# Vision tower on one core: two pixel buffers, squares in halves, side pixels written in runs of tokens, and new orders of the engines

**Profile.** The page is one execution under the profiler, slowest core; times in us unless marked ns, Lnnn a source line. Parts: engine busy times, 40 slices in busy tenths (PEclk is TensorE's granted clock), DMA queues, the critical chain, the costliest instruction groups (busy, mean ns, idle before and its releaser), DMA issues.

```text
span 5181.6 us, 100532 instructions
## 1 busy us (share of the span) xinstructions
PE 4400.9 (85%) x27908; PEld 3483.7 (67%) x27908; DVE 4744.8 (92%) x23859; ACT 3406.9 (66%) x9197; POOL 2880.5 (56%) x4987
## 2 busy tenths in 40 slices
PE   5788888888898888898888888888988888988885
PEld 4667667667676666676676676676766666766763
DVE  3799999999999999999999999999999999999996
ACT  3666666666666666666666666666676666666663
POOL 3555555555555565556565555555555555565653
PEclk8889898889898899898898998898988898988986
DMA  3110110110111111101101101101101101111100
GB/s 82 19 22 12 21 22 12 22 22 12 22 19 15 22 19 14 22 13 20 22 13 20 22 13 21 22 12 22 22 12 22 22 12 22 15 19 22 16 8 4
DMA packets 164396, 99.41 MB, mean 19 GB/s; under 512 B 62642, under 2 KB 163356, under 8 KB 163612
## 3 DMA queue, kind: packets, MB, share of 16 engines
q1 hardware_dynamic: 163836, 92.98, 14.1%
HBM read 82.51 MB, written 9.63 MB: 18 GB/s over the span
## 4 chain that ended last, share of the span: by engine, by line
PE 52%; ACT 18%; POOL 10%; DMA 9%; SPq 5%; issue 3%; DVE 3%; POOLq 0%; ACTq 0%; DVEq 0%
PE TOKB L360 17%; DMA xw<-in_x 9%; PE PROJ L408 7%; ACT x_side L781 5%; PE PROJ L398 5%; SPq L301 5%; ACT x_side L788 3%; PE PTB L504 3%; ACT xw L773 3%; POOL xq L1174 2%; PE S L463 2%; PE AVB L521 2%; ACT x_side L793 2%; ACT xq L800 2%; DVE sc L1465 2%
## 5 line engine op out<-in xcount | busy, mean ns | idle before, releaser
L1465 DVE MATCH_REPLACE8 sc<-m,sc 128x196 f32<-128x196 f32 x7104 | 2376.3, 338 | 0.0
L1461 DVE MAX8 m<-sc 128x8 f32<-128x196 f32 x7104 | 2160.0, 342 | 82.2 <-ACT xs L867 62.6
L1249 POOL TENSOR_TENSOR rv<-rs,mone 128x2 f32<-128x2 f32 (+1 forms) x608 | 423.1, 696 | 1374.7 <-ACT z L875 1374.6
L360 PE MATMUL TOKB<-w_tok,xw 128*98 128x193 f32 x3072 | 727.9, 395 | 432.2 <-issue 219.4
L360 PEld LDWEIGHTS TOKB<-w_tok,xw 128*98 128x98 f32 x3072 | 636.1, 261 | 504.7 <-issue 261.8
L1241 POOL TENSOR_TENSOR xs<-xs,se 128x392 f32<-128x392 f32 x576 | 607.0, 1056 | 286.2 <-ACT xs L864 180.3
L875 ACT ACTIVATE z<-z,mn 128x196 f32<-128x196 f32 x1184 | 535.1, 458 | 93.2 <-DVE mn L1476 91.3
L398 PE MATMUL PROJ<-xnT,w_qkv 96*128 96x196 f32 x3072 | 581.8, 333 | 3.8 <-ACT xnT L829 3.4
L360 PE MATMUL TOKB<-w_tok,x_side 128*98 128x193 f32 x3072 | 556.0, 326 | 0.0
L1252 POOL TENSOR_SCALAR z<-z,rv 128x196 f32<-128x196 f32 x1184 | 505.3, 439 | 60.8
L398 PEld LDWEIGHTS PROJ<-xnT,w_qkv 96*128 96x128 f32 x3072 | 509.1, 191 | 13.9 <-issue 8.8
(11 more groups left out here) (182 smaller groups left out, 7555.2 us busy)
## 6 DMA issues: line engine op xcount, KB each, us to landing
xw<-in_x SPq DMA_DIRECT2D x384, 182.0 KB
out_tokens<-o SPq DMA_DIRECT2D x64, 147.0 KB
xw<-in_x SPq DMA_DIRECT2D x384, 7.0 KB
w_tok<-in_wcorner SPq DMA_DIRECT2D x1, 2304.0 KB
ql<-qT SPq DMA_DIRECT2D x128, 6.0 KB, 1.9
w_qkv<-in_wqkv SPq DMA_DIRECT2D x1, 1728.0 KB
xq<-in_wcenter SPq DMA_DIRECT2D x1, 1152.0 KB
qT<-in_wqt SPq DMA_DIRECT2D x1, 576.0 KB
```

Of the source, the lines that this page charges most:

```text
L360: mm(tok_view[:, ic, 0:DIM + 1], toks, w_tok[:, i, :], start=(i == 0), stop=(i == STEPS - 1))
L1249: step(P.tensor_tensor(rv[i][:, 0:cols], rs[i][:, 0:cols], mone[:, 0:cols], ALU.pow), 1)
L1461: V.max(top[:, t, :], sc[i][:, j, :]).then_inc(steps, 1)
L1465: V.match_replace(out=sc[i][:, j, :], in_to_replace=top[:, t, :], in_values=sc[i][:, j, :], imm_value=-BIG).then_inc(steps, 1)
```

**Timings so far.**

| what | value |
|---|---|
| time, median of 3 runs | 5185.16 us (5181.37 to 5188.61) |
| profiled execution, own time | 5183.41 us |
| its span in the trace | 5181.6 us |
| TensorE busy | 4400.9 us (85%) |
| VectorE busy | 4744.8 us (92%) |
| ScalarE busy | 3406.9 us (66%) |
| GpSimd busy | 2880.5 us (56%) |
| mean granted TensorE clock | 0.894 |
| MAX8, MATCH_REPLACE8 | 7104 each, 342 and 338 ns |

**Task.**

```python
parts = [x] + [_shift2d(x, HALF * s[2], HALF * s[0]) for s in shifts]   # x and four shifts by 8 pixels
patches = jnp.concatenate(parts, axis=1)...                             # 16x16 patches, 5*3 channels: [B, 196, 3840]
h = ((patches - mu) * rsqrt(var + 1e-5) * gamma + beta) @ W.T + b       # [64, 196, 192]
a = layernorm(h)
dots = q @ k.T * scale; se = dots.mean(over heads); dots[diagonal] = -inf
dots = where(in top 147 of the row, dots, -inf) + se
h = h + softmax(dots) @ v @ w_out + b_out
Xn = l2_normalize(layernorm(h))
logits = einsum('bmd,dnp->bmnp', Xn, slots)       # 32 slots; D: softmax over tokens, C: over slots
h = h + combine(C, up(gelu(down(D.T @ Xn))))
```

**Change tried.** There are two pixel buffers, used in turn, each with a semaphore of its own; `xq` holds half an image, so that squares and sums come in two halves. The load of image n waits for the readers of image n - 2 instead of n - 1, and is issued one image earlier in the list. Since the side pixels still have one buffer, `side_left` and `pack_side` now wait for the products of the image before. The four kinds of side copies are written in runs of 13 tokens, with ScalarE's reads at a stride of 16 numbers instead of its writes. All engines but VectorE and SyncE get new orders in `pair` and in the lists ahead of it; the lines of `pair` below are those around the logits, old and new.

```diff
-        xw = sb("xw", [128, GRID, IMG])
-        xq = sb("xq", [128, GRID * NBLK, HALF])
+        xw = [sb(f"xw{i}", [128, GRID, IMG]) for i in range(2)]
+        xq = sb("xq", [KWIN, GRID * NBLK // 2, HALF])
...
             def reload(n):
-                sp.wait_ge(tok_mm, n)
-                sp.wait_ge(squared, n)
-                sp.wait_ge(sides, n)
+                if n < 2:
+                    sp.wait_ge(init_pool, 3)
+                else:
+                    sp.wait_ge(tok_mm, n - 1)
+                    sp.wait_ge(squared, 2 * (n - 1))
+                    sp.wait_ge(sides, n - 1)
                 load(n)
...
             reload(1)
+            reload(2)
             spread_q(0)
             for b in range(B):
-                reload(b + 2)
+                reload(b + 3)
...
             def side_left(n):
-                act.wait_ge(x_in, (n + 1) * 16 * XDMAS)
-                nc.scalar.copy(xs_[0:KWIN, 0:HALF, :, 1:GRID].rearrange("k t a w -> k a w t"), own[0:KWIN, :, 0:GRID - 1, HALF:PATCH])
+                act.wait_ge(x_in[n % 2], (n // 2 + 1) * 16 * XDMAS)
+                if not zero(n):
+                    act.wait_ge(tok_mm, n)
+                nc.scalar.copy(xs_[0:KWIN, 0:HALF, :, 1:GRID],
+                               own[n % 2][0:KWIN, :, 0:GRID - 1, HALF:PATCH].rearrange("k a w t -> k t a w"))
...
-            def square(n):
-                act.wait_ge(x_in, (n + 1) * 16 * XDMAS)
-                if not zero(n):
-                    act.wait_ge(q8_sums, n)
-                A(xq[0:KWIN].rearrange("p a b -> p (a b)"), xw[0:KWIN].rearrange("p a b -> p (a b)"),
+            def square(n, part):
+                act.wait_ge(x_in[n % 2], (n // 2 + 1) * 16 * XDMAS)
+                if not (zero(n) and part == 0):
+                    act.wait_ge(sq_step, n * SQ_STEPS + 4 * part)
+                h0, h1 = part * (GRID // 2), (part + 1) * (GRID // 2)
+                A(xq[:].rearrange("p a b -> p (a b)"), xw[n % 2][0:KWIN, h0:h1, :].rearrange("p a b -> p (a b)"),
                   ACT.Square).then_inc(squared, 1)
...
         # TensorE, pair(b), first image
                 qk(b + 1, 3)
-                turn_xf(b - 1)
+                slot_logits(b - 1)
                 qk(b + 1, 4)
-                turn_probs(b, 3)
+                turn_probs(b, 4)
                 qk(b + 1, 5)
-                slot_logits(b - 1)
-                turn_probs(b, 4)
...
         # ScalarE, pair(b), first image: pixels two images ahead become three
-                pack_own(b + 2)
-                side_left(b + 2)
-                pack_side(b + 2)
...
-                square(b + 2)
+                pack_own(b + 3)
+                square(b + 3, 0)
...
         # GpSimd, pair(b), first image
                 normalise(b, 2)
-                sums4(b + 2, 0)
                 norm2(b - 1)
                 normalise(b, 3)
-                sums4(b + 2, 1)
+                add_mean(b, 6)
+                sums4(b + 3, 0, 0)
...
         # TensorE, ahead of the first pair
             qk(0, 1)
-            scores01(0, 0)
             qk(0, 2)
...
             spread_mean(0)
+            scores01(0, 0)
```

More of the change, by code:

```diff
@@ L64 @@
 SUM_ROWS = GRID * NBLK // 4
+SQ_STEPS = 8
 XDMAS = 4 * CH
@@ L233, in tower @@
         init_pool, init_dve, init_act, init_pe = sem("init_pool"), sem("init_dve"), sem("init_act"), sem("init_pe")
-        x_in = sem("x_in")
+        x_in = [sem(f"x_in{i}") for i in range(2)]
         packed, squared, q8_sums, sides = sem("packed"), sem("squared"), sem("q8_sums"), sem("sides")
@@ L295, in load @@
                     for dst, src in (
[L296 to L299, removed]
+                        (xw[n % 2][r:r + PATCH, 1:GRID, :], inner),
+                        (xw[n % 2][r + PATCH:r + WIN, 0:GRID - 1, :], inner),
+                        (xw[n % 2][r + HALF:r + PATCH, 0, :], x[n, c, 0:HALF, :]),
+                        (xw[n % 2][r + PATCH:r + PATCH + HALF, GRID - 1, :], x[n, c, IMG - HALF:IMG, :]),
                     ):
-                        sp.dma_start(dst, src).then_inc(x_in, 16)
+                        sp.dma_start(dst, src).then_inc(x_in[n % 2], 16)
             @existing
@@ L613, in pair @@
             def pair(b):
+                up(b - 2)
+                tokens(b + 1, 40, 44)
+                combine(b - 2)
+                turn_probs(b - 1, 8)
                 scores01(b, 3)
-                tokens(b + 1, 40, 44)
-                turn_probs(b - 1, 8)
+                attend(b - 1, 2)
                 tokens(b + 1, 44, 48)
-                attend(b - 1, 2)
-                mean_squares(b + 1)
                 out_proj(b - 1, 0)
                 turn_probs(b, 0)
+                mean_squares(b + 1)
@@ L623, in pair @@
                 scores2(b, 5)
                 out_proj(b - 1, 1)
-                scores01(b, 6)
-                turn_tokens(b + 1)
                 tokens(b + 2, 0, 4)
                 turn_probs(b, 1)
+                scores01(b, 6)
                 tokens(b + 2, 4, 16)
+                turn_tokens(b + 1)
+                tokens(b + 2, 16, 20)
+                turn_probs(b, 2)
+                tokens(b + 2, 20, 24)
                 qk(b + 1, 0)
-                turn_probs(b, 2)
+                scores2(b, 8)
@@ L643, in pair @@
                 mean_left(b + 1)
-                scores2(b, 8)
+                tokens(b + 2, 24, 28)
                 mean_scores(b + 1)
-                scores01(b + 1, 0)
-                tokens(b + 2, 24, 28)
+                turn_probs(b, 5)
+                tokens(b + 2, 28, 32)
+                turn_cd(b - 1)
                 spread_mean(b + 1)
-                turn_probs(b, 5)
+                tokens(b + 2, 32, 36)
+                mix(b - 1)
                 scores_left(b + 1)
-                turn_cd(b - 1)
@@ L664, in pair @@
                 scores2(b + 1, 2)
-                tokens(b + 2, 36, 48)
+                vv(b + 1, 3)
+                tokens(b + 2, 44, 48)
                 mean_squares(b + 2)
@@ L670, in pair @@
                 attend(b, 0)
+                tokens(b + 3, 0, 4)
+                turn_probs(b + 1, 0)
                 attend(b, 1)
                 scores2(b + 1, 5)
-                turn_probs(b + 1, 0)
-                tokens(b + 3, 0, 4)
+                tokens(b + 3, 4, 8)
                 attend(b, 2)
+                tokens(b + 3, 8, 12)
                 turn_tokens(b + 2)
-                tokens(b + 3, 4, 12)
-                out_proj(b, 0)
+                scores01(b + 1, 6)
                 turn_probs(b + 1, 1)
                 qk(b + 2, 0)
-                scores01(b + 1, 6)
+                out_proj(b, 0)
                 qk(b + 2, 1)
-                out_proj(b, 1)
                 turn_probs(b + 1, 2)
@@ L686, in pair @@
                 attend(b + 1, 0)
+                out_proj(b, 1)
                 qk(b + 2, 3)
+                turn_probs(b + 1, 3)
+                qk(b + 2, 4)
                 tokens(b + 3, 12, 16)
-                qk(b + 2, 4)
-                turn_probs(b + 1, 3)
                 qk(b + 2, 5)
@@ L711, in pair @@
                 vv(b + 2, 1)
+                turn_cd(b)
                 tokens(b + 3, 32, 36)
-                up(b)
+                mix(b)
                 vv(b + 2, 2)
-                combine(b)
+                down(b)
                 turn_probs(b + 1, 7)
@@ L750, in _ @@
             mean_left(0)
-            scores2(0, 2)
             mean_scores(0)
             spread_mean(0)
-            for u in range(4):
-                vv(0, u)
+            scores01(0, 0)
+            vv(0, 0)
+            vv(0, 1)
+            vv(0, 2)
+            vv(0, 3)
+            scores2(0, 2)
             tokens(1, 0, 40)
@@ L764, in _ @@
             A = nc.scalar.activation
-            own = xw[:].rearrange("k a (w t) -> k a w t", t=PATCH)
+            own = [t[:].rearrange("k a (w t) -> k a w t", t=PATCH) for t in xw]
             @existing
             def pack_own(n):
-                act.wait_ge(x_in, (n + 1) * 16 * XDMAS)
+                act.wait_ge(x_in[n % 2], (n // 2 + 1) * 16 * XDMAS)
                 for c in range(CH):
-                    last = nc.scalar.copy(own[KWIN:128, :, :, c * QCOL:(c + 1) * QCOL],
-                                          own[c * WIN:(c + 1) * WIN, :, :, INNER_STEPS:PATCH])
+                    last = nc.scalar.copy(own[n % 2][KWIN:128, :, :, c * QCOL:(c + 1) * QCOL],
+                                          own[n % 2][c * WIN:(c + 1) * WIN, :, :, INNER_STEPS:PATCH])
                 last.then_inc(packed, 1)
@@ L778, in pack_side @@
             def pack_side(n):
+                if not zero(n):
+                    act.wait_ge(tok_mm, n)
                 for c in range(CH):
-                    nc.scalar.copy(xs_[KWIN:128, c * QCOL:(c + 1) * QCOL, :, 0:GRID - 1].rearrange("k t a w -> k a w t"),
-                                   own[c * WIN:(c + 1) * WIN, :, 1:GRID, QCOL:HALF])
```

(217 more changed lines are left out.)

97 lines of the change are left out of this document (39 added, 58 removed).

**Effect.** The edit saved 3.9% of the run time.

The changed kernel takes 4981.88 us (4978.49 to 4984.96, 4 runs) against 5183.85 us before: ratio 0.961, interval 0.959 to 0.963, about 202 us less. The forecast of 4915 us was 67 us too low, inside its range of 4885 to 5030.

A forecast was written before the change was run, and what follows sets the result against it. The prediction took VectorE to bound the kernel, with one wait for the logits to remove: 5185 - 280 (waits) + 10 (start) = 4915 us, between 4885 and 5030.

The forecast's parts named there:

- VectorE bounds the kernel, but does not run without a break.: In the middle: VectorE is busy 75.5 us of 80 us an image; the missing 4.5 us are one wait at slot_max.
- The logits are late because the pixels are.: Chain from an image's load over side copies, squares, sums and norm2 to the logits, 46 us after the load began.
- Norm2 ahead of the sums, the logits two projections earlier.: New list orders: norm2 first in the first image of a pair, slot_logits two projections earlier; no size of their own given.
- So the 279.9 us should go nearly whole.: VectorE's slot_max waits in 61 images, 4.6 us each, would nearly vanish; if a third stays, about 5010 us.
- VectorE's own instructions do not change.: VectorE's list: the change leaves its instructions alone, 75.5 us an image; TensorE's 69.2 us still fits under that.
- I estimate 10 us lost: At the start: first scores come after the remaining projections, where VectorE already stands 62.6 us; 10 us lost.
- Shorter side copies only relieve ScalarE, which is off the path.: ScalarE's side copies: their shortening was to relieve only that engine; no gain in time was counted for it.
- The way to the other side: Single side-pixel buffer delays copies; if TensorE stands 0.4 us an image longer, about 5210 us; slower was given 0.05.
- The sum: Whole kernel: 5185 us less 280 of slot_max waits plus 10 lost at the start gives 4915 us.

**Why the prediction was nearly right, and which step failed.**

**The main cause.** Loading an image ahead, which the second buffer allows, is what made the kernel faster. With the new buffers and the old lists of the engines it took 4990.6 us against 5185.0 before; with only the load held back to its old place on top of that, 5184.8. So 194 of the 202 us hang on the load, at least in the old lists. In the new lists a held load was not tried: ScalarE's list there has the packing of image b + 3 ahead of work that TensorE needs to finish image b + 2, so by the lists both would wait for ever.

**"VectorE bounds the kernel, but does not run without a break."** This names the wrong engine for before. VectorE was 92% busy and yet had 3% of the chain that ended last; the chain was a round, from the load over the copies, the squares, the sums and the products to the next load. The place where VectorE stood was slot_max, the step that takes the maxima of the expert logits. When slot_max was moved 4.8 us later in VectorE's list, the kernel before took 5185.5 us, as ever, and part of the idle time went to other waits. What was right is the floor: an image could not take less than the 75.5 us of VectorE's own work, with its operations as dear as they were. So the idle time bounded the gain, but whether the round would get that short was not worked out; only TensorE's 69.2 us of work were set against it. With the old lists on the new buffers VectorE still stood 200.4 us at slot_max, 3 us an image, and only with the new lists and slot_max two rounds later in odd images did it not stand at all in 1280 us of the middle. That the forecast came as near as 67 us is in part luck.

**"The logits are late because the pixels are."** Right for the time, by the two runs on the load above. For the wait itself only in part: with the load out of the way and the old lists, 200.4 of 307.2 us at slot_max stayed, and nearly all the rest of those 194 us was in VectorE's busy time, 4662.1 us against 4744.8.

**Norm2 ahead of the sums, the logits two projections earlier.** The new lists did shorten the wait at slot_max, 200.4 us with the old lists on the new buffers, 92.1 with the new ones. The time moved by 9 us only (4990.6 and 4981.9, ratios to before with intervals that overlap). VectorE's account shows where the rest went: the last operation of each selection, which adds two tiles, has 95 us more busy time with the new lists (513.8 against 419.1), as dear again as in the kernel before (501.8). This was not foreseen. What the old lists would give with slot_max later was not tried.

**"So the 279.9 us should go nearly whole."** These were VectorE's waits at slot_max in all images but the last. This is the step that failed: 63 us stayed, 2.0 us in each odd image. They are a matter of the logits against a fixed place in VectorE's list: with slot_max two rounds later in odd images the wait was gone and the kernel took 4878.1 us. The trace shows TensorE late there, behind 7 us of side copies that ScalarE makes ahead of the last probabilities; it stands 5.6 us for them, and does the next products at half speed:

```profile
2613.36 0.60 PE L509 MATMUL PTB<-idf,z 128*98 128x128 f32 x4
2619.57 0.64 PE L509 MATMUL PTB<-idf,z 128*98 128x128 f32 x2 [5.61 <-ACT pT L911]
2622.06 2.91 PE L526 MATMUL AVB<-pT,v 98*64 98x196 f32 x16 [1.85 <-issue]
```

That the logits are late by these copies is argued, not shown: moved behind the probabilities they held the next scores and projections instead, and the kernel took 5183.5 us.

**"VectorE's own instructions do not change."** They do not, but their time does: 7.5 us more busy time in the changed kernel, and between 4631 and 4752 us over the runs with the same instructions. The last operation of a selection takes 345 to 350 ns on average where nothing of GpSimd overlaps it, and longer beside GpSimd's additions of two large tiles: its mean is 469 ns in the changed kernel and 363 with most of these additions replaced by fills, where the kernel took 4904.1 us. The Trainium skill, page "SBUF — State Buffer", section "Who interferes with whom", says that an instruction of VectorE with two inputs in SBUF contends with one of GpSimd that reads SBUF, but not with one that only writes it. The traces agree on both: 0.34 to 0.36 us beside a fill, up to 1.17 beside an addition. Beside GpSimd's `tensor_scalar` on one tile, a reader too, it is mostly GpSimd that pays: in the changed kernel 175 of VectorE's operations that overlapped nothing else of GpSimd took 0.34 to 0.36 us, while the `tensor_scalar` took 0.64 us on average where it overlapped one of them and 0.43 where it did not.

**"I estimate 10 us lost" at the start.** The first selection did come 12 us later (first MAX8 at 103.8 instead of 91.8 us), but the later waits of the start shrank, and the idle time outside slot_max grew by 3.2 us.

**"Shorter side copies only relieve ScalarE, which is off the path."** They are hardly shorter (2747 against 2828 ns, 1419 and 1457 against 1450). And ScalarE was on the path: it had 18% of the chain of the kernel before, the side copies among it, as the prediction's own account of the chain says.

**The way to the other side** was that the one buffer of the side pixels makes their copies late and TensorE stands longer for them. This did not come: TensorE's wait for the last side copy fell from 212.8 us to 17.4. The copies can still do harm, by what they hold up behind them in ScalarE's list: another place for them cost all of the gain.

**The sum**, 5185 - 280 + 10 = 4915 us, was 67 us short of 4982: the 63 us of wait that stayed and the 7.5 us of dearer operations, less the smaller loss outside slot_max (about 7 us). Of the 3 us left, 1.6 are a longer wait in the last image (28.9 against 27.3); the others are the spread of the runs and of the traces.

**What to carry to other kernels.**

The engine with the largest busy share need not set the pace: look whether it is in the chain that ended last, and take its own work as the floor for what a shorter round can bring. A buffer pays by when its load may start; hold the load back in a test and see whether the gain goes. An order that shifts GpSimd's additions onto a VectorE operation with two inputs in SBUF (here 0.68 us on average beside them, 0.35 alone) can lose what it wins elsewhere, so compare the means of the same instruction before and after.

**What the runs showed of the hardware.**

The same 1184 VectorE operations, the last ones of the selections, kept VectorE busy for 389.8 to 513.8 us, by what GpSimd did at the time. Of these from the kernel after, two of a selection in a stretch of GpSimd's additions (start us, us):

```profile
2579.84 0.64 DVE L1533 CUSTOM_DVE_ANT_0 z<-sc,xs 128x196 f32<-128x196 f32 x1
...
2580.42 0.69 DVE L1533 CUSTOM_DVE_ANT_0 z<-sc,xs 128x196 f32<-128x196 f32 x1
```

```profile
2579.25 1.02 POOL L1267 TENSOR_TENSOR xs<-xs,se 128x392 f32<-128x392 f32 x1
2580.22 0.66 POOL L1212 TENSOR_TENSOR q<-xq 96x196 f32<-96x196 f32 x1
```

Each ends within 0.25 us of the end of an addition, at 2580.27 and 2580.88.

Beside GpSimd's `tensor_scalar`, which reads one tile, it is GpSimd that takes longer. Of these pairs of it in the same trace, the first has two of VectorE's operations beside it, the second has none:

```profile
2640.22 1.28 POOL L1278 TENSOR_SCALAR z<-z,rv 128x196 f32<-128x196 f32 x2
...
2646.82 0.83 POOL L1278 TENSOR_SCALAR z<-z,rv 128x196 f32<-128x196 f32 x2
```

```profile
2640.66 0.34 DVE L1533 CUSTOM_DVE_ANT_0 z<-sc,xs 128x196 f32<-128x196 f32 x1
...
2640.94 0.35 DVE L1533 CUSTOM_DVE_ANT_0 z<-sc,xs 128x196 f32<-128x196 f32 x1
```

TensorE's clock fell after it had stood. In the kernel after, the busy us of TensorE (first behind the length) and the granted clock (the third number from the end), before and after it stood 5.6 us for the last probabilities of an image:

```profile
2600.00:2613.00 13.00, 11.01 (x68) 7.25 (x66) 13.00 (x69) 7.95 (x24) 5.16 (x10) 1.00 0.21 40
...
2620.00:2626.00 6.00, 4.15 (x21) 2.97 (x21) 6.00 (x33) 4.93 (x16) 3.90 (x7) 0.50 0.01 1
```

At 0.50, which is 1.2 GHz, sixteen products of the attention took 2.91 us; at 1.00, from 2628.11 on, 1.60. With the change the mean granted clock rose from 0.894 to 0.926 and TensorE's busy time fell from 4400.9 to 4276.1 us for the same 27908 products; that its shorter waits raised the clock fits, but no run parts it from the rest of the change.

ScalarE's copies that change the order of pixels take 1.9 ns an element whether the writes stride (2828 ns for 1456 elements before) or the reads do (2747 ns after).
